# The first norm's factors written to DRAM by partition, in 128 runs of 16 bytes, and read back in that order

**Trace summary.** The page is one execution under the profiler, slowest core; times in us unless marked ns, Lnnn a source line. Parts: engine busy times, 40 slices in busy tenths (PEclk is TensorE's granted clock), DMA queues, the critical chain, the costliest instruction groups (busy, mean ns, idle before and its releaser), DMA issues.

```text
span 1063.4 us, 24070 instructions
## 1 busy us (share of the span) xinstructions
PE 935.2 (88%) x8988; PEld 797.0 (75%) x8988; DVE 668.0 (63%) x1082; ACT 555.2 (52%) x1255; POOL 458.6 (43%) x394
## 2 busy tenths in 40 slices
PE   5668898979979799797998989989898998979898
PEld 4457686868868588686877878878687886868787
DVE  3737586574865648566575866657476575757743
ACT  4536455544555456454565555556455555644542
POOL 4345335353443434434353443535344353532533
PEclk9769998998989999898999999999899999989999
DMA  4210011011100001101011110101011011100000
GB/s 172 81 30 21 31 38 34 2 40 30 39 30 16 25 28 39 30 20 30 20 40 30 39 30 20 30 20 40 30 39 30 1 39 30 40 10 1 21 21 20
DMA packets 31354, 34.05 MB, mean 32 GB/s; under 512 B 9056, under 2 KB 26656, under 8 KB 31200
## 3 DMA queue, kind: packets, MB, share of 16 engines
q1 hardware_dynamic: 31104, 33.59, 10.2%
q10 hardware_dynamic: 224, 0.10, 0.0%
HBM read 25.27 MB, written 8.42 MB: 32 GB/s over the span
## 4 chain that ended last, share of the span: by engine, by line
PE 68%; issue 14%; ACT 6%; POOL 5%; DVE 3%; DMA 2%; ACTq 1%; POOLq 0%; DVEq 0%; SPq 0%
PE ps L1080 6%; PE ps L1219 6%; PE ps L1081 6%; PE ps L1082 6%; PE ps L1220 5%; PE ps L1225 5%; PE ps L1235 4%; PE ps L1238 4%; PE ps L1236 4%; PE ps L1191 4%; PE ps L1108 3%; PE ps L1181 3%; PE ps L1206 3%; PE ps L1109 3%; PE ps L1111 3%
## 5 line engine op out<-in xcount | busy, mean ns | idle before, releaser
L285 POOL TENSOR_TENSOR h_lo<-h,h_hi 128x512 fp32r<-128x512 f32 x128 | 164.0, 1286 | 165.6 <-ACT h_hi L512 161.7
L291 POOL TENSOR_TENSOR probs<-probs,recip 128x512 f32<-128x512 f32 x128 | 140.2, 1095 | 214.3 <-DVE recip L823 157.8
L834 DVE SCALAR_TENSOR_TENSOR shared<-shared,ps 128x512 f32<-128x512 f32 x128 | 87.6, 685 | 161.0 <-ACT shared L507 159.9
L1080 PE MATMUL ps<-out_w_hi,h_hi 128*128 128x256 f32 x512 | 149.8, 293 | 6.2 <-issue 5.6
L1081 PE MATMUL ps<-out_w_lo,h_hi 128*128 128x256 f32 x512 | 148.1, 289 | 3.2 <-issue 3.2
L1082 PE MATMUL ps<-out_w_hi,h_lo 128*128 128x256 f32 x512 | 147.4, 288 | 0.0
L512 ACT CAST h_hi<-h 128x512 fp32r<-128x512 f32 x128 | 79.1, 618 | 92.9 <-DVE h L841 92.0
L507 ACT ACTIVATE shared<-ps 128x512 f32<-128x512 f32 x128 | 76.4, 597 | 94.5 <-PE ps L1225 91.7
L1219 PE MATMUL ps<-xn_hi,gate_w_hi 128*128 128x512 f32 x256 | 116.2, 454 | 2.6 <-DVE shared L834 1.2
L1220 PE MATMUL ps<-xn_hi,gate_w_lo 128*128 128x512 f32 x256 | 106.4, 416 | 5.0 <-issue 5.0
L1081 PEld LDWEIGHTS ps<-out_w_lo,h_hi 128*128 128x128 f32 x512 | 100.7, 197 | 11.1 <-issue 9.2
(11 more groups left out here) (92 smaller groups left out, 2048.9 us busy)
## 6 DMA issues: line engine op xcount, KB each, us to landing
x_in<-in_x SPq DMA_DIRECT2D x16, 512.0 KB, 3.4
xT_in<-in_xT SPq DMA_DIRECT2D x16, 512.0 KB, 3.3
out<-result SPq DMA_DIRECT2D x15, 512.0 KB, 3.0
inv_all<-inv_rows SPq DMA_DIRECT2D x15, 256.0 KB, 5.0
shared<-in_attT SPq DMA_DIRECT2D x1, 1024.0 KB, 7.6
shared<-in_gateT SPq DMA_DIRECT2D x1, 1024.0 KB, 9.5
shared<-in_hidT SPq DMA_DIRECT2D x1, 1024.0 KB, 4.9
shared<-in_outT SPq DMA_DIRECT2D x1, 1024.0 KB, 5.7
```

Of the source, the lines that this page charges most:

```text
L285: nc.gpsimd.tensor_tensor(h_lo[:, j % KEPT, :], h[:, j % 2, :], h_hi[:, j % KEPT, :].bitcast(F32), ALU.subtract).then_inc(h_lo_done, 1)
L291: nc.gpsimd.tensor_tensor(own, own, recip[:, p % TOGETHER, :].unsqueeze(2).to_broadcast([P, SEQS, L]), ALU.mult).then_inc(divided, 1)
L834: nc.vector.scalar_tensor_tensor(act_g[:, :], act_g[:, :], 1.0, ps[:, GATE, :], ALU.add, ALU.mult).then_inc(silu_done, 1)
L1080: nc.tensor.matmul(dst, a_hi, b_hi, start=first, stop=False, skip_group_check=skip)
```

**Starting point.**

- median of 3 runs: 1056.92 us
- profiled execution, its own time: 1065.48 us
- its span: 1063.4 us
- TensorE busy: 935.2 us (88%)
- VectorE, ScalarE, GpSimd busy: 668.0, 555.2, 458.6 us
- chain that ended last, by engine: PE 68%, issue 14%, ACT 6%, POOL 5%, DVE 3%, DMA 2%
- mean granted TensorE clock: 0.947
- `scale_rows` (L738): idle of VectorE until the factors' DMA: 36.6 us in 15
- SyncE's wait for the write of the factors: 115.1 us in 13, longest 10.8

**Task.**

```python
def _tc_rmsnorm(x, t, gw, gb, bw, bb):
    g = (t @ gw.T + gb)[:, None, :]
    b = (t @ bw.T + bb)[:, None, :]
    inv_rms = jax.lax.rsqrt(jnp.mean(x * x, axis=-1, keepdims=True) + EPS)
    return g * x * inv_rms + b
...
x = x + _attention(_tc_rmsnorm(x, t, g1w, g1b, b1w, b1b), Wq, Wk, Wv, Wo)   # 16 heads of 16
return x + _swiglu(_tc_rmsnorm(x, t, g2w, g2b, b2w, b2b), gate_w, hid_w, out_w)   # hidden 1024
```

**Change tried.** The DRAM tensor is laid out by partition, so that each partition's four factors are 16 contiguous bytes. The read back is still 512 contiguous factors to each of 128 partitions, now in the order (partition, block), and `scale_rows` walks them with a stride of four factors. `row_maxima` gets one more wait, for `shift` four pairs earlier, which ran before it on the same engine.

```diff
-        inv1_rows = nc.dram_tensor("inv1_rows", (BLK, P), F32, kind="Internal").ap()
+        inv1_rows = nc.dram_tensor("inv1_rows", (P, BLK), F32, kind="Internal").ap()
...
-                    sp.dma_start(inv1_rows.rearrange("k p -> p k"), inv1[:, :],
-                                 allow_slow_non_contiguous=True).then_inc(inv1_out, 16)
+                    sp.dma_start(inv1_rows, inv1[:, :]).then_inc(inv1_out, 16)
                     sp.wait_ge(inv1_out, 16 * t + 16)
-                    sp.dma_start(inv1_all[:, :], inv1_rows.rearrange("k p -> (k p)").unsqueeze(0).to_broadcast([P, TOK])
+                    sp.dma_start(inv1_all[:, :], inv1_rows.rearrange("p k -> (p k)").unsqueeze(0).to_broadcast([P, TOK])
                                  ).then_inc(inv1_in, 16)
...
-                    factors = ps[:, PAIR, :]
+                    factors = ps[:, PAIR, :].rearrange("p (k q) -> p k q", k=BLK)
                 else:
                     dve.wait_ge(inv1_in, 16 * u)
-                    factors = inv1_all[:, :]
+                    factors = inv1_all[:, :].rearrange("p (q k) -> p k q", k=BLK)
                 wait(dve, xn1_lo_done, CH * u)
-                nc.vector.tensor_tensor(xn1[:, :, :], xT_in[:, :, :], factors.unsqueeze(1).to_broadcast([P, CH, TOK]),
+                nc.vector.tensor_tensor(xn1[:, :, :].rearrange("p c (k q) -> p c k q", k=BLK),
+                                        xT_in[:, :, :].rearrange("p c (k q) -> p c k q", k=BLK),
+                                        factors.unsqueeze(1).to_broadcast([P, CH, BLK, P]),
                                         ALU.mult).then_inc(scaled1, 1)
...
             def row_maxima(t, p):
                 dve.wait_ge(score_mm, ROUNDS * t + p // TOGETHER + 1)
+                wait(dve, shift_done, PAIRS * t + p - TOGETHER + 1)
```

**Effect.** Run time went down by 6.6%.

The changed kernel takes 987.15 us (median; 984.96 to 987.27) against 1056.37 us of the kernel before: a ratio of 0.9337, with a 95% interval of 0.9316 to 0.9359. The profiled span fell from 1063.4 to 985.2 us. Between the second and the last write of the factors, 13 iterations apart, the iteration fell from (928.41 - 104.06) / 13 = 63.41 us to (854.82 - 103.89) / 13 = 57.76 us; 13 times this difference is 73 of the 78 us.

The account below looks back on a forecast made before the run. TensorE bounds the loop, stopped by the factors' write. Removing some 4 of 5 us standstill and most of the slow-clock stretch saves 5 us over 14 iterations, 70 us: 990 us predicted, range 957 to 1030 us.

Parts of the forecast that it names:

- What bounds the kernel: Main loop: TensorE bounds it, yet the factors' write stops it; idle 45.3 us at L1206, 5.0 at L1220.
- Why TensorE stood still: TensorE, 428.81 to 434.56 us, inside one group of products: lacks instructions, whose fetch waits behind the small runs.
- The prediction's rival: TensorE's standstill is a fixed-place instruction refill whatever the transfer does; strided multiply doubles; about 1064 us; slower by over 0.3%: 0.04.
- How long the write takes: SyncE's write of the factors: 8.7 us with 512 runs of 4 bytes, estimated 3 to 4 us with 128 runs.
- The lateness of the factors: VectorE's multiply: factors arrive some 5 us earlier, removing its 1.96 us idle and keeping the chain to the projections in step.
- The clock: TensorE after the standstill: clock at about half for some 5 us, costing about 2 us more each time.
- Waits that come sooner: TensorE meets GpSimd's divisions and ScalarE's copies sooner, which may hand back a third of the gain or nothing.
- The sum: Whole loop: some 4 of 5 us standstill and most of the slow stretch, 5 us over 14 iterations, 70 us.
- The strided multiply: VectorE's multiply by the factors, now strided: should stay near 1.23 us.

**Why the prediction was right, and where it was not.**

The main cause of the gain is that the write of the factors, in runs of 16 bytes and no longer of 4, lands 1.4 us after its issue in most iterations, where it took 8.5 to 11.2 us. The late landing did two kinds of harm at once, in the same microseconds of each iteration. The factors came late for VectorE's multiply: with a write of 128 runs but the read held back to 9.7 us the kernel took 1061.50 us, as much as the kernel before (1060.52 us beside it). And TensorE, sometimes ScalarE, stood still in the middle of their work while the small writes landed: with a multiply that waits for no transfer, 512 runs of 4 bytes took 1041.13 us and 128 runs of 16 bytes 975.88 us. Through what the small writes stop an engine is open.

The two don't add up. Singly they cost 65 us (the small writes) and about 74 us (the lateness, 1061.50 against the changed kernel's 987.15, which were not measured side by side). Together they cost 69 us where the change was measured, and 91 us on another chip (1076.64 against 985.63, with one more transfer in the changed kernel). A TensorE that has already stood 5 us meets the late divisions with nothing left to wait for. The iterations of the kernel before show it: at 866.02 us TensorE did not stand during the write, the multiply waited 4.94 us and TensorE 4.56 us for a division, and the next write came 62.4 us later; at 425.33 us TensorE stood 5.74 us, the multiply waited 1.96 us, and the next came after 64.2 us. The changed kernel needs 57.7 us. The rows of the first of these iterations, and behind them one of the second, VectorE's wait for a copy of TensorE's late result:

```profile
866.02 0.36 SPq L246 DMA_DIRECT2D inv_rows<-inv  x1
879.96 1.23 DVE L738 TENSOR_TENSOR xn<-xT_in,inv_all 128x1024 f32<-128x1024 f32 x1 [4.94 <-DMA inv_all<-inv_rows]
883.69 1.12 PE L1191 MATMUL ps<-consts_sb,probs 128*128 128x128 f32 x4 [4.56 <-POOL probs L291]
...
435.74 0.69 DVE L828 TENSOR_TENSOR attT_lo<-ps,attT_hi 128x512 fp32r<-128x512 f32 x1 [2.83 <-ACT attT_hi L527]
```

- **What bounds the kernel.** The prediction said that TensorE does and that the write stops it. Right: its waits put down to "issue", 45.3 us at the products of values and probabilities alone, are gone, and its busy share rose from 88% to 93%. But the engines ahead of it matter as much: late factors alone cost the whole gain, through a division on GpSimd that TensorE waits for.
- **Why TensorE stood still.** The prediction read it as a lack of instructions whose fetch waits behind the small runs. This step failed. From 250 to 900 us, inside the loop, the kernel before has no packet on an instruction queue, and the DMA engines served the 512 runs in about 0.6 us and then stood idle. That the small writes cause the standstill is shown by the pair without the factors, 1041.13 and 975.88 us; through what they act is not. The prediction's rival, a refill of instructions at a fixed place that the transfer does not touch, is out: the longest pause comes at L1206 in 8 of 14 iterations, but at L1220, L1080 or L1081 in others, and with 128 runs it is gone.
- **How long the write takes.** Predicted 3 to 4 us with 128 runs, measured 1.4 us (2.0 to 2.6 in some iterations). The prediction named no row for its figure and counted runs. Their number is not what made the write long: an added write of 512 runs of 16 bytes landed in 2.9 us. The size of 4 bytes made the 8.7 us.
- **The lateness of the factors.** The prediction treated the factors' 5 us as a companion that keeps VectorE in step, with 1.96 us of idle to win. This was the step most under-sized. Those 1.96 us were what was left after TensorE's standstill had delayed VectorE as well: in that iteration VectorE had already waited 2.83 us for ScalarE's copy of TensorE's late result. Against an undelayed VectorE, in the run with the read held back, the lateness was 3.9 to 5.4 us in each iteration, enough to undo the whole gain.
- **The clock.** Predicted as about 2 us of loss each time, from products of 512 columns at 0.63 us against 0.39. The granted clock was 0.51 from 435 to 440 us of the kernel before, and such products run at 0.39 us right behind the write in the changed kernel. Right. It isn't a mark of the standstill, though: a plain wait of 4.41 us in the run with the read held back was followed by 0.50.
- **Waits that come sooner.** They were to hand back up to a third. TensorE's waits for GpSimd's divisions went from 17.3 to 14.8 us and those for ScalarE's copies of the values stayed at 15.4 us, so nothing was handed back there.
- **The sum.** 5 us over 14 iterations, 70 us, against 69 us between the medians and 5.65 us an iteration in the traces. That it came out so near is in part luck: the sum counts TensorE's standstill alone, and with the factors still late that gain would not have appeared.
- **The strided multiply.** It was to stay near 1.23 us; it takes 2.03. With 128 runs and a contiguous multiply by a constant tile an iteration took 56.93 us against 57.76, some 11 us in all. That kernel also lacks the new wait of `row_maxima` and waits for no factors, so the share of the multiply is likely but not isolated.

**What to carry to other kernels.**

Lay a small tensor in DRAM out so that each partition writes one run: 2 KB as 128 runs of 16 bytes landed in 1.4 us, as 512 runs of 4 bytes in 8.2 to 11.2 us, and while those landed engines with no data to wait for stood still. The idle time in front of a late transfer shows its lateness only against a neighbour that is itself delayed: 1.96 us seen, 3.9 to 5.4 us without the neighbour's delay. When two delays lie over each other, take each away alone before you share out the gain between them.

**What the runs showed of the hardware.**

- A write of 512 runs of 4 bytes to DRAM kept the DMA engines busy for about 0.6 us and landed after 8.2 to 11.2 us; another write issued 3 us behind it, of 128 runs of 16 bytes, then took 6.4 to 9.3 us instead of 1.4.
- During it TensorE stood up to 5.9 us inside a group of products that had begun, and ScalarE up to 6.2 us ahead of a copy whose products TensorE had finished. Why is open.
- A chain of eight writes of 16 bytes, each awaited, took 8.3 us (483.55 to 491.82), a little over 1 us for each.
- With an operand that steps by 16 bytes, a multiply of 128 x 1024 f32 took 2.03 us instead of 1.23. The changed kernel's first multiply, written with the same loops but over contiguous factors in PSUM, took 1.22 us. GpSimd's division that began at the same moment took longer too. The timeline of GpSimd in the changed kernel, and in the one with the contiguous multiply, two divisions in each row:

```profile
517.60 4.47 POOL L290 TENSOR_TENSOR probs<-probs,recip 128x512 f32<-128x512 f32 x2 [0.29 <-DVE recip L825]
```

```profile
511.78 3.67 POOL L293 TENSOR_TENSOR probs<-probs,recip 128x512 f32<-128x512 f32 x2 [0.28 <-DVE recip L827]
```

Alone a division takes 1.04 us. The pair is longer by 0.80 us where the multiply is longer by 0.80 us, as if the first division made little progress until VectorE's multiply was done; no run here was made to test that.
